# Moving the first context pair into the input stage, and one matmul finish out of a cross-attention loop

### What does this kernel compute?

```python
q = (query @ Wq + bq).reshape(B, Nq, H, D).transpose(0, 2, 1, 3)       # 64 batches, 32 queries, 16 heads of 16
k = (key_value @ Wk + bk).reshape(B, Nkv, H, D).transpose(0, 2, 1, 3)  # 257 keys
v = (key_value @ Wv + bv).reshape(B, Nkv, H, D).transpose(0, 2, 1, 3)
attn = jnp.einsum('bhqd,bhkd->bhqk', q, k) * scale
attn = jnp.clip(attn, -CLAMP, CLAMP)
attn = jax.nn.softmax(attn, axis=-1)
x = jnp.einsum('bhqk,bhkd->bqhd', attn, v).reshape(B, Nq, Cq)
return x @ Wo + bo
...
x = x + _L0_xattn_ref(_layernorm(x, axis=-1), ctx_768, ...)
x = x + _L0_attn_ref(_layernorm(x, axis=-1), ...)
x = x + _L0_ffn_ref(_layernorm(x, axis=-1), ...)
```

### Which lines change?

It does four things. The spreading at a group's end is a broadcast copy on GpSimd into 32 x 32 blocks and two transposes on VectorE; the eight matmuls of `finish` and ScalarE's copy of their result are gone. So that blocks of 32 match, the columns of Wq, Wk and the biases are reordered to even heads, then odd heads, when they are split, and `weigh` reads the weights in the matching order. The first pair's transposes, keys and values and the second pair's transposes stand between the blocks of the input stage, with the loads reordered to suit, and the buffers and helpers they need are declared before it. The subtraction for the low part of Wv moves to GpSimd. Behind the barrier, the loop and SP's order of loads there are as before, without the work already done.

```diff
+        def even_odd(w):
+
+            return w.rearrange("p a (c j r d) -> p (a c) r j d", c=DC, j=HG, r=2)
+        def by_row_half(w):
+
+            return w.rearrange("p a (c r j d) -> p (a c) r j d", c=DC, j=HG, r=2)
...
+                        load_x(0)
+                        load_context(sp, 0, 0)
+                        load_kv(0, xwk)
                         sp.dma_start(wqraw[:], xwq.rearrange("(c p) n -> p c n", p=P)).then_inc(wq_in, 16)
-                        for b in range(1, 4):
-                            sp.dma_start(X[:, 4 * b:4 * b + 4, :], x_v[:, 4 * b:4 * b + 4, :]).then_inc(x_in[b], 16)
-                        for k, w in enumerate((xwk, xwv)):
-                            sp.dma_start(kvraw[:, k, 0, :], w[0:P, :]).then_inc(kv_in, 16)
-                            sp.dma_start(kvraw[0:64, k, 1, :], w[P:C, :]).then_inc(kv_in, 16)
-                            sp.dma_start(kvraw[64:P, k, 1, :], w[P:C, :]).then_inc(kv_in, 16)
+                        load_x(1)
+                        load_x(2)
+                        load_kv(1, xwv)
                         sp.dma_start(ctxl[:], ctx[:, LAST, :]).then_inc(cl_in, 16)
-                        for k in range(2):
-                            load_context(sp, k, k)
+                        load_context(sp, 1, 1)
+                        load_x(3)
...
+                        def split_kv(k):
+                            act.wait_ge(kv_in[k], 48)
+                            if k:
+                                last = nc.scalar.activation(KVh[:, k], kvraw[:, k], ACT.Copy)
+                            else:
+                                for r in range(2):
+                                    last = nc.scalar.activation(by_row_half(KVh[:, k])[:, :, r], even_odd(kvraw[:, k])[:, :, r], ACT.Copy)
+                            last.then_inc(kv_hi, 1)
...
+                        for n in range(DC * DC):
+                            for r in range(2):
+                                last = nc.vector.scalar_tensor_tensor(by_row_half(WQl[:])[:, n, r], even_odd(wqraw[:])[:, n, r], -SCALE,
+                                                                      by_row_half(WQh[:].bitcast(f32))[:, n, r], ALU.mult, ALU.subtract)
+                        last.then_inc(wq_lo, 1)
...
+                        pe.wait_ge(ident_ready, 1)
+                        for h in range(2):
+                            transpose_low(pe, 0, 0, LOADS, h)
+                        pe.wait_ge(brow_ready, 1)
+                        nc.tensor.transpose(pb[:, 6, 0:64], brow[:], ident[0:64, 0:64]).then_inc(bias_t, 1)
+                        for h in range(2):
+                            transpose_high(pe, 0, 0, h)
                         transpose_x(0)
-                        transpose_x(1)
+                        pe.wait_ge(kvk_lo, 1)
+                        keys(pe, 0, 0, 0)
+                        keys(pe, 0, 0, 1)
                         pe.wait_ge(wq_lo, 1)
                         project(0)
-                        transpose_x(2)
+                        for h in range(2):
+                            transpose_low(pe, 1, 1, LOADS, h)
                         pe.wait_ge(cl_in, 16)
+                        pe.wait_ge(bq_scaled, 1)
                         nc.tensor.transpose(pb[:, 6, 0:B], ctxl[:, 0:P], ident[0:B, 0:B])
                         nc.tensor.transpose(pb[0:64, 6, B:2 * B], ctxl[:, P:C], ident[0:B, 0:B]).then_inc(cl_t, 1)
+                        transpose_x(1)
+                        transpose_x(2)
+                        last_tokens()
                         project(1)
+                        for h in range(2):
+                            transpose_high(pe, 1, 1, h)
                         transpose_x(3)
                         project(2)
...
                         project(3)
+                        values(pe, 0, 0, 0)
+                        values(pe, 0, 0, 1)
...
-            RST, PST = sc("RST", [P, NHG * G, T]), sc("PST", [P, NHG * G, T])
+            RST, PST = (sc(n, [P, DC * G, 2, HD]) for n in ("RST", "PST"))
+            RT, PLT = (sc(n, [P, DC * G, T]) for n in ("RT", "PLT"))
             parts = [sc(f"part{k}", [P, DC * G, T]) for k in range(2)]
-            recip_rows = sc("recip_rows", [P, DC * P])
...
-                        reach(pool, rt_done, i)
+                        def per_channel(dst, src):
+                            for c in range(DC):
+                                v = src[:, c * 2:c * 2 + 2, :].rearrange("p r b -> p b r").unsqueeze(3).broadcast_to([P, G, 2, HD])
+                                last = nc.gpsimd.tensor_copy(dst[:, c * G:c * G + G], v)
+                            return last
+
+                        reach(pool, turned, i * 2)
                         pool.wait_ge(recip_done, i * 2 + 2)
                         apart(pool)
-                        sid = stacked_id[:].unsqueeze(1).broadcast_to([P, NHG * G, T])
-                        nc.gpsimd.tensor_tensor(RST[:], sid, recip[:].rearrange("p g b -> p (g b)").unsqueeze(2).broadcast_to([P, NHG * G, T]),
-                                                ALU.mult).then_inc(rst_ready, 1)
+                        per_channel(RST, recip).then_inc(rst_ready, 1)
                         pool.wait_ge(pl_copied, i * 4 + 4)
-                        nc.gpsimd.tensor_tensor(PST[:], sid, PL[:].rearrange("p g b -> p (g b)").unsqueeze(2).broadcast_to([P, NHG * G, T]),
-                                                ALU.mult).then_inc(pst_ready, 1)
+                        apart(pool)
+                        per_channel(PST, PL).then_inc(pst_ready, 1)
...
-                    def reciprocal_rows(i):
-                        act.wait_ge(rt_done, i + 1)
-                        reach(act, m_free, i)
-                        nc.scalar.activation(recip_rows[:], psM[1], ACT.Copy).then_inc(m_copied, 1)
...
                     def finish_first(i):
                         o = psO.rearrange("p (cb e q) -> p cb e q", e=2, q=T)
-                        dve.wait_ge(rt_done, i + 1)
                         vl = VLT[:, :, bass.ds(i * G, G)].unsqueeze(3).broadcast_to([P, DC, G, T])
+                        dve.wait_ge(pst_ready, i + 1)
+                        nc.vector.transpose(PLT[:].rearrange("p n q -> p (n q)"), PST[:].rearrange("p n r d -> p (n r d)")).then_inc(turned, 1)
+                        dve.wait_ge(rst_ready, i + 1)
+                        reach(dve, scaled, i)
+                        nc.vector.transpose(RT[:].rearrange("p n q -> p (n q)"), RST[:].rearrange("p n r d -> p (n r d)")).then_inc(turned, 1)
+                        dve.wait_ge(turned, i * 2 + 1)
                         nc.vector.tensor_tensor(parts[0][:].rearrange("p (c b) q -> p c b q", c=DC),
-                                                psM[0].rearrange("p (c b q) -> p c b q", c=DC, b=G), vl, ALU.mult).then_inc(fin_step, 1)
+                                                PLT[:].rearrange("p (c b) q -> p c b q", c=DC), vl, ALU.mult).then_inc(fin_step, 1)
                         dve.wait_ge(fin_step, i * 3 + 1)
+                        dve.wait_ge(pv_done, i * 4 + 4)
                         nc.vector.scalar_tensor_tensor(parts[1][:], o[:, :, 0, :], pair_mask[:, 0:1], parts[0][:],
...
                     def finish_scale(i):
                         dve.wait_ge(fin_step, i * 3 + 3)
-                        dve.wait_ge(m_copied, i + 1)
+                        dve.wait_ge(turned, i * 2 + 2)
                         nc.vector.tensor_tensor(OT[:, bass.ds(i, 1), :, :].rearrange("p a c t -> p (a c t)"),
-                                                parts[0][:].rearrange("p cb q -> p (cb q)"), recip_rows[:],
-                                                ALU.mult).then_inc(m_free, 1)
...
                                     r = slice(32 * jj, 32 * jj + 32)
                                     last = nc.tensor.matmul(psO[r, o:o + 64], VR[par][:, k, kt, c * P + 32 * jj:c * P + 32 * jj + 32],
-                                                            PTs[k][:, kt, (c * 4 + jj) * 64:(c * 4 + jj) * 64 + 64],
+                                                            PTs[k][:, kt, :].rearrange("p (g j q) -> p g j q", g=NHG, j=HG)[:, 2 * c:2 * c + 2, jj, :],
                                                             start=(j, kt, c) == (0, 0, 0),
                                                             stop=(j, kt, c) == (G - 1, KT - 1, DC - 1), skip_group_check=True)
                         last.then_inc(pv_done, 1)
-                    def finish(i, keys_out):
-                        pe.wait_ge(rst_ready, i + 1)
-                        pe.wait_ge(pst_ready, i + 1)
-                        pe.wait_ge(k_lo, keys_out)
-                        for m, rst in enumerate((PST, RST)):
-                            for par in range(2):
-                                o = psM[m][ROWS[par], :].rearrange("p (c n) -> p c n", c=DC)
```

(207 more changed lines are left out.)

288 lines of the change are left out of this document (95 added, 193 removed).

### What does the profiler show before the change?

The page is one execution under the profiler, slowest core; times in us unless marked ns, Lnnn a source line. Parts: engine busy times, 40 slices in busy tenths (PEclk is TensorE's granted clock), DMA queues, the critical chain, the costliest instruction groups (busy, mean ns, idle before and its releaser), DMA issues. The chain is left out here.

```text
span 688.1 us, 26183 instructions
## 1 busy us (share of the span) xinstructions
PE 633.1 (92%) x9178; PEld 530.3 (77%) x9178; DVE 507.0 (74%) x1547; ACT 421.8 (61%) x1152; POOL 302.9 (44%) x550
## 2 busy tenths in 40 slices
PE   2978999999999999999998689969999999999996
PEld 2857888888889888888886578757777777777774
DVE  5726677677677677777676488567889898898973
ACT  3527788788788787788787266533445444553432
POOL 5112644444544444544443424123565445645533
PEclk9979999999999999999999799998999999999999
DMA  7061211211211211211200000000000000000000
GB/s 216 1 183 48 57 45 40 53 30 46 53 43 41 53 31 45 53 45 39 53 8 2 18 0 0 2 2 1 9 17 8 8 8 8 15 8 8 8 17 16
DMA packets 46561, 23.06 MB, mean 34 GB/s; under 512 B 20864, under 2 KB 46016, under 8 KB 46528
## 3 DMA queue, kind: packets, MB, share of 16 engines
q1 hardware_dynamic: 46464, 22.62, 12.2%
q0 software_dynamic: 64, 0.00, 0.1%
HBM read 20.51 MB, written 2.10 MB: 33 GB/s over the span
## 5 line engine op out<-in xcount | busy, mean ns | idle before, releaser
L572 ACT ACTIVATE PR<-SC,neg_max 128x257 f32<-128x257 f32 x256 | 128.3, 512 | 0.0
L631 DVE TENSOR_SCALAR_CACHE_REDUCE SC<-pb 128x257 f32<-128x257 f32 x256 | 98.1, 421 | 37.2 <-PE pb L805 37.2
L487 POOL COPY PL<-PR 128x4 f32<-128x4 f32 x64 | 12.3, 192 | 157.8 <-ACT PR L572 157.8
L805 PE MATMUL pb<-KR,QB 64*128 64x258 f32 x768 | 80.1, 301 | 0.0
L637 DVE COPY PTs<-pb 128x512 f32<-128x512 f32 x64 | 44.0, 687 | 39.9 <-PE pb L819 39.9
L819 PE MATMUL pb<-ident,PR 64*128 64x64 f32 x1024 | 58.3, 228 | 6.4 <-issue 1.5
L819 PEld LDWEIGHTS pb<-ident,PR 64*128 64x128 f32 x1024 | 45.8, 138 | 17.9 <-issue 16.7
L805 PEld LDWEIGHTS pb<-KR,QB 64*128 64x128 f32 x768 | 59.0, 186 | 0.2 <-issue 0.2
L1511 ACT ACTIVATE weighted<-pb,gw 128x256 f32<-128x256 f32 x64 | 26.8, 472 | 50.9 <-PE pb L938 50.9
L622 DVE SCALAR_TENSOR_TENSOR KR<-pb,bk,KR 128x512 fp32r<-128x512 f32 x64 | 47.7, 747 | 11.4 <-ACT KR L554 11.4
L768 PE MATMUL pb<-KVh,TR 64*128 64x256 f32 x512 | 56.1, 294 | 0.0
(11 more groups left out here) (245 smaller groups left out, 1913.4 us busy)
## 6 DMA issues: line engine op xcount, KB each, us to landing
CXl<-in_ctx_dram SPq DMA_DIRECT2D x64, 128.0 KB, 2.5
CXh<-in_ctx_dram SPq DMA_DIRECT2D x64, 64.0 KB, 2.4
X<-in_x_dram SPq DMA_DIRECT2D x4, 512.0 KB, 8.4
OT<-in_L_ffn_w_dram SPq DMA_DIRECT2D x16, 128.0 KB, 2.1
out_dram<-X SPq DMA_DIRECT2D x16, 128.0 KB, 1.7
QT<-n_L_ffn_w_shared_in_dram SPq DMA_DIRECT2D x1, 512.0 KB, 6.8
QT<-in_L_ffn_w_shared_dram SPq DMA_DIRECT2D x1, 512.0 KB, 7.1
wqraw<-in_L_xattn_Wq_dram SPq DMA_DIRECT2D x1, 256.0 KB, 3.7
```

The costliest lines, as they stand in the source:

```text
L572: nc.scalar.activation(PR[k][:, g, :], SC[k][:, g, :], ACT.Exp, bias=neg_max[k][:, g:g + 1], scale=-1.0, accum_out=sums[par][:, g, k:k + 1 ...
L631: nc.vector.tensor_scalar(SC[k][:, g, :], psS[r][:, 0:S], -CLAMP, CLAMP, ALU.max, ALU.min, accum_out=neg_max[k][:, g:g + 1]).then_inc(clip ...
L805: last = nc.tensor.matmul(psS[h][:, 0:SP_], q, KR[k][ROWS[h], c, kb, x, :], start=m == 0, stop=m == 2)
```

### How long did it take before?

| what | value |
| --- | --- |
| time, median of 3 | 690.63 us (688.91 to 693.51) |
| the profiled execution | 689.9 us; its span 688.1 us, mean granted clock 0.979 |
| busy over the span | PE 92%, DVE 74%, ACT 61%, POOL 44% |
| 15 to 30 us (input stage) | PE 14.98, DVE 12.45, ACT 10.96 of 15 us; clock 1.00 |
| 42 to 50 us (first context pair) | PE 7.70 of 8 us at a granted clock of 0.50; DMA share 1.02 and 0.96 |
| 100 to 200 us (attention loop) | PE 99.13, DVE 72.77, ACT 80.70, POOL 48.10 of 100 us; clock 1.00 |
| one group of the loop | 20.60 us, from one multiplication with the last values (L651) at 204.32 us to the next at 224.92 us |

### Did it help?

Faster: a run takes 1.6% less time than it did.

The changed kernel takes 680.13 us (median of 4, 676.63 to 683.95) where the kernel before took 690.31 us (median of 4, 688.91 to 693.51). The ratio is 0.9844, with a 95% interval of 0.9814 to 0.9875: 10.2 us, or 1.6%, faster. The profiled execution took 680.72 us.

What follows compares the result with a forecast made beforehand. The prediction took TensorE to bound the attention loop. Its terms, loop 15 us, clips -1.5, tail 2 and hand-over 0.5, summed to a gain of 16 us: 674.5 us, 80% range 666 to 682.

Steps and rivals of the forecast that it cites:

- the hand-over: The way from the input stage into the loop, across the barrier: little expected, net gain 0 to 1 us, summed as 0.5 us.
- Loop: Group ends in the attention loop: eight spreading matmuls leave TensorE, 1.0 us in each of fifteen groups, 15 us.
- late clips: VectorE's clips in the loop, later behind its two new transposes: may cost 0.1 us a group, summed as 1.5 us.
- Tail: Serial sixteenth finish behind the loop: matmuls and copy go, transposes run under the last weighing, 2 us gained.
- The wait behind the barrier: TensorE waits for the third pair's context until 13.7 us behind the barrier instead of 18.4 us, saving 4.7 us.
- The length of the input stage: Stage ahead of the loop's barrier: becomes about 2.5 us longer, counted in the hand-over.
- The forecast's own way to slower: Input stage stretched by 8 us, clips delayed so TensorE's microsecond returns as a wait: about 696 us; slower by over 1%, 0.03.
- The clock behind the wait: After TensorE's idle stretch behind the barrier the clock is likely low again, costing some 2 us.

### Why was the prediction right in its total and wrong at the hand-over?

The measured 680.1 us lies near the upper end of the forecast (674.5 us, 666 to 682). The gain comes from the eight matmuls that left TensorE in each group, 0.92 us a group over the loop, and from the tail behind it; the change gives part of it back in its input stage. Shown: with the new group end alone, on the old input stage, the kernel took 674.5 us, 16.3 us less than before (1.5 us of it ahead of the loop); with the whole change 680.1 us. The total held because the range was wide, not because every term did. In the profiled executions the gain was 9.1 us where 16 us were forecast: the hand-over from the input stage to the loop cost 5.6 us up to the first group's end where a gain of 0.5 us was forecast, the stages behind the loop took 2.2 us more, and the loop with its tail gave 16.9 us where 15.5 us were forecast.

**Loop: right.** The forecast took 1.0 us of TensorE off each of fifteen groups and let late clips give back 0.1 us. A group went from 20.63 to 19.71 us, 0.92 us less, in the whole change, and to 19.72 us with the new group end alone. TensorE was the bound there (99.13 of 100 us busy), and VectorE had room for two transposes of 0.43 and 0.40 us. The page "VectorE: DVE Perf Modes" of the Trainium skill says, in "The three transpose paths", that VectorE transposes in independent blocks of 32 x 32 only; the change's reordering of heads answers to that, and the trace agrees in so far as two such operations, with no matmul, now do the spreading.

**Tail: right.** The forecast was 2 us. From the start of the last weighing to the set-up it was 387.60 - 382.33 = 5.3 us before and 376.31 - 373.32 = 3.0 us after. Together, loop and tail were forecast to give 15.5 us. From the first group's even heads to the set-up they gave 16.9 us (387.60 - 81.0 = 306.6 us before, 376.31 - 86.6 = 289.7 us after). The stretch from the third context to the set-up gave 15.6 us; that it comes so close to the forecast is chance, since the loss at low clock behind the wait, 1.3 us, which the forecast had put at 2 us and counted with the hand-over, lies in it.

**The wait behind the barrier: right.** The forecast said that TensorE would reach the third pair's context early and wait for it until 13.7 us behind the barrier, since that load stands behind the later weights in SP's queue. It waited until 60.20 - 46.22 = 14.0 us behind it, and 18.4 us had become 14.0 us where 13.7 us were forecast. With those loads issued first, the wait fell from 10.5 to 2.3 us and the kernel took 672.2 us instead of 680.1 us, some 1.3 us of it by an earlier barrier: this is the largest single loss that the runs show. Of the 15 us that the input stage freed behind the barrier (TensorE was done there after 3.5 us, where it had reached the third context after 18.4 us), 10.5 us were spent waiting for a transfer that nothing had moved.

**The length of the input stage: mis-sized.** The term "the input stage becomes about 2.5 us longer" was 8.7 us in the trace (barrier at 46.22 instead of 37.49 us). Against the earlier barrier of the run with the new group end on the old input stage (35.42 us) it is 10.8 us. It made the hand-over a loss of 4.3 us up to the third context, and of 5.6 us with the low clock behind it, where a gain of 0 to 1 us was forecast. The forecast's own way to slower had this stage 8 us longer and the clips so late that TensorE's microsecond returned as a wait; the first half came true in size, the second did not. By an estimate, about half of the 8.7 us is clock. The forecast counted low clock only behind the wait, and took the input stage at full speed because it ran so before; the changed one spent about 10.2 us at 0.50. With extra transposes in the gap ahead of that stretch it was 3.4 us, and the barrier came at 43.23 us, 3.0 us earlier. By that pair, 0.44 us for each us at half clock, an estimate for a stage with no low stretch is 46.2 - 10.2 x 0.44 = 41.7 us, so 4.5 us of the 8.7 us would be clock and 4.2 us the longer list of work. A third execution, with the context loads issued first, lies between: 6.8 us at half clock, barrier at 44.96 us. On VectorE the three agree within 0.2 us up to 24 us, so the difference arises behind that. The split remains an estimate from these three; no run kept the clock up through the whole stage.

**Behind the loop.** The stages that the change does not touch took 302.7 us instead of 300.5 us in the two profiled executions, and 301.2 to 302.5 us in the three others. The run with the new group end on the old input stage is among them (302.5 us), so the new input stage is not needed for it. The mean granted clock of these stages was 0.97 before and 0.96 in the four others; what makes the difference was not tried.

**The clock behind the wait: right.** After 10.5 us without work the granted clock was 0.50 from 60 to 64.5 us. The page "TensorE: Matmul & The Clock Gate" of the Trainium skill says under "HAM oscillation" that a wait for a DMA can put TensorE back to half clock, so that the next work starts slow; the trace agrees here. The clock also fell, from 51.5 to 58 us, in the run with the context loads first, where that wait was 2.3 us.

### What carries over to other kernels?

Work moved ahead of a barrier pays only up to the next thing that the bound engine needs behind it. Ask when that lands, and move its load with the work: here the order of one queue was worth some 6.6 to 7.9 us. And when work is added to a stage, price it by rows at either clock: the clock that the stage had before, 1.00 here, did not carry over to the changed one, which spent some 10.2 us at 0.50.

### What did the runs show of the hardware that was not expected?

- The clock fell to 0.50 in the input stage behind a stretch in which the profile shows TensorE fully busy: 6.00 of 6 us with the extra transposes (the fall at about 27.8 us), and 7.95 of 8 us (20 to 28 us, the fall at 29 us) with the new group end on the old input stage. In both, the small matmuls on the last context rows ran just ahead of the fall. The kernel before ran the same small matmuls from 29.1 to 32.7 us, with no idle time from 20 to 34 us, and kept 1.00. Idle time that the profile shows is thus not the whole cause, and the rest stays open.
- One input stage, unchanged, gave low stretches of about 10.2 and 6.8 us and barriers at 46.22 and 44.96 us in two kernels that differ only behind the barrier. So the clock's part of this stage differed between two executions by more than 1 us.
- GpSimd's two broadcast copies for one spread took 0.52 us, half of the 1.05 us multiplication with a 0/1 matrix that they replace.
